# Filter bias written by ScalarE, output normalisation on GpSimd, and a new order around the shift in a pipelined graph kernel

## The chip, the cores and the metric

The kernel runs on one core of one Trainium2 chip. The metric is the device time of one execution in microseconds (us). TensorE does the matrix products, VectorE, ScalarE and GpSimd the rest, and SyncE issues the DMAs.

## The reference

Two graph layers over 64 graphs of 128 nodes and 128 features, each followed by a residual and a layer norm. Cut to what matters (`ssp(x)` is softplus(x) - ln 2):

```python
f_ij = exp(-0.5 / (widths * widths) * (d_ij[..., None] - offsets) ** 2)      # 20 Gaussians per edge
rcut = 0.5 * (cos(d_ij * (pi / 5.0)) + 1.0) * (d_ij < 5.0)
y = x @ w_in2f
W = ssp(f_ij @ fw1 + fb1) @ fw2 + fb2                                       # filter, fb2 its bias
agg = einsum('bjf,bijf->bif', y, W * rcut[..., None])
x = layernorm(x + ssp(agg @ ow1 + ob1) @ ow2 + ob2)
norm_adj = adj / adj.sum(axis=-1, keepdims=True)
out = einsum('bnf,of->bno', einsum('bnm,bmf->bnf', norm_adj, x), W1) + b1
x = layernorm(x + where(out >= 0, out, 0.01 * out))
```

## The kernel before

The 64 graphs are worked on in 32 pairs. Few edges are shorter than the cutoff, so the filter is computed for 12 slots per node of a pair only (three groups, `g` = 0, 1, 2, of four slots), and the products are scattered to their targets by matmuls against marked matrices `OH`.

All of it is one software pipeline written out by hand. Each engine runs `steps(step)`, and in step `u` each stage works on another pair: `a1` = u+1 (keys and largest values), `a` = u (ranking, gathering, slot values `SV`, cutoff weights `RC`, Gaussians `FT`), `b1` = u-1 (hidden filter layer `H`, `E`, `S`), `b2` = u-2 (filter banks `Wb`, products `P`, scatter into `AG`), `c1` = u-3 (output layer, `AGG`, `L2`, `S2`), `n1` = u-4 (first norm, `Z` to `X1`, then the second layer) and `n2` = u-5 (second norm, `Z2` to `OUT`). The order on an engine is the order of calls in its `step`; between engines there are semaphores only. An engine that waits holds back all that is behind it on that engine.

What the change touches, by engine:

- TensorE. `w_group(n, g)` computes a filter bank: `filter_out` first writes the bias `b2` with a bfloat16 matmul (`b2_rows` against `ones_h`, 512 columns) and then adds four products. Two banks of accumulator memory, `Wb0` and `Wb1`, take turns. `pe_agg2` needs `X1`, `pe_ow2` needs `S2`, `spread` needs `VB`, `pe_out` needs `A2K`.
- VectorE. `times_y(n, g)` makes `P` from a bank, `select` makes `SEL` from what `rank` left in `M`, `v_stats` and `v_moments` give `st` and `mv` of both norms together, `v_shift` gives `shift`, which needs ScalarE's `rstd`.
- ScalarE. `act_rstd` gives `rstd`, `act_norm` applies a norm (`X1` and `OUT`), `hidden_soft` gives `S`, `row_sums` sums the rows of the adjacency `ADN` with an accumulator, `repeat_values` gives `VB`, `aggregate_and_keys` gives `A2K`, `gaussians` gives `SQ` and `FT`.
- GpSimd. In a step: `residual` (`Z2`), `marks` (four of the twelve `OH`), `biased_input` (`XB`), `zero_rows` (`YW0`), and `cutoff`, a chain of small operations from `usq` to `RC`, which waits for the slot values of this step.

The profile calls `Z2` and `Z` both Z, `X1` X, `L2` L, `S2` S, `OUT` OUT; ops on `usq2` read usq.

Of the kernel before, what the change touches and what calls it, by code (L numbers as in the profile page):

```python
# [42 lines left out]
G = 2  # L43
# [5 lines left out]
RING = 3  # L49
# [18 lines left out]
def build(nc, x, xT, adj, adjT, weights, biases, out):  # L68
    ctx = ExitStack()
    with ctx:  # L70
# [158 lines left out]
        oh_pool = sem("oh_pool")  # L229
        flag_v = sem("flag_v")  # L230
# [111 lines left out]
        def _(pool):  # L342
# [55 lines left out]

            def step(u):
# [37 lines left out]
        def _(act):  # L437
# [15 lines left out]

            def keep_rows(n):
# [14 lines left out]

            def row_sums(n):  # L470
                landed(act, loadD, n)
                after(act, s["rn_ready"], n - 1)
                act_rowsum(act, s, n, n % RING)
# [45 lines left out]
            def step(u):  # L519
# [17 lines left out]
                if on(n1):  # L537
                    row_sums(n1)
                if on(u - 1):
                    hidden_exp(u - 1)  # L540
                if on(n1) or on(n2):
                    act_rstd(act, s, norms + 1, 0 if on(n1) else 1, 2 if on(n2) else 1)
                if on(u):
                    overflow_rows(u)
                if on(n1):
                    act_norm(act, s, norms + 1, 0, Z, X1[:, n1 % RING, :], s["x1_ready"])
                if on(u - 1):
                    hidden_soft(u - 1)
# [5 lines left out]
                if on(u):
                    repeat_values(u)
                if on(n2):
                    if n2 >= RING:
                        landed(act, stored, n2 - RING)
                    act_norm(act, s, norms + 1, 1, Z2, OUT[:, n2 % RING, :], s["out_ready"])
# [73 lines left out]
        def _(v):  # L633
# [163 lines left out]
            def step(u):  # L797
# [163 lines left out]
        def mm(o, w, m, start=True, stop=True):  # L961
            return nc.tensor.matmul(o, w, m, start=start, stop=stop)  # L962
# [32 lines left out]
        def _(pe):  # L995
# [219 lines left out]
```

## Time and profile before

| | |
|---|---|
| median of 3 runs | 433.17 us (432.82 to 436.73) |
| the profiled execution | 435.0 us |
| its span, first to last instruction | 433.2 us |
| TensorE matmul | 388.2 us busy, 90% |
| VectorE | 342.0 us busy, 79% |
| ScalarE | 325.7 us busy, 75% |
| GpSimd | 277.2 us busy, 64% |
| mean granted TensorE clock | 0.965 |

The rows below come from this one profiled execution. Busy shares are over the whole span with its start and end; what the steady part looks like is read from the time-ordered views. A row of the timeline may hold several like instructions; the distance from its start to the start of the next row is what it costs its engine, since the printed lengths overlap a little.

### The profile page before, as it was taken

The page shows a single profiled execution, that of the slowest core. Times are in us where ns is not written, and L with a number is a line of the kernel's source. Part 1 is how long each engine was busy: PE and PEld are TensorE (multiplying, and loading weights), DVE is VectorE, ACT ScalarE, POOL GpSimd, SP SyncE. Part 2 cuts the span into 40 slices and gives each one's busy share as a digit, 9 for nine tenths or more (in the row PEclk, how much of TensorE's full clock was granted, in tenths as well). Part 3 has the DMA queues.
Part 4 walks back from the last instruction along what each step waited for, and adds up shares of the span by engine and source line. Part 5 has one row for each costly group of instructions (what it writes and reads, how often), then busy time and mean ns, then how long its engine had stood idle before and what let it go on. Part 6 is the DMA issues. An engine that isn't in the chain of part 4 may idle for free.

```text
span 433.2 us, 11254 instructions
## 1 busy us (share of the span) xinstructions
PE 388.2 (90%) x3120; PEld 347.3 (80%) x3120; DVE 342.0 (79%) x1650; ACT 325.7 (75%) x811; POOL 277.2 (64%) x678
## 2 busy tenths in 40 slices
PE   4689999999999999999999999999999999999732
PEld 3468888798889887888889888898889888899621
DVE  7767888889888888899888888889888888877332
ACT  3566778788888887888888888888888888785452
POOL 0776776667777776667777776667777776674000
PEclk9979999999999999999999999999999999999855
DMA  5101112211112112111221112111121101100000
GB/s 177 49 28 49 49 50 64 59 41 51 61 62 64 47 53 63 51 49 51 63 61 62 42 60 62 62 40 60 51 63 63 53 22 39 51 24 15 12 14 25
DMA packets 23535, 22.31 MB, mean 52 GB/s; under 512 B 2608, under 2 KB 23344, under 8 KB 23472
## 3 DMA queue, kind: packets, MB, share of 16 engines
q1 hardware_dynamic: 23472, 21.58, 16.1%
q8 instruction: 26, 0.43, 0.4%
q14 instruction: 37, 0.30, 0.2%
HBM read 17.38 MB, written 4.19 MB: 50 GB/s over the span
## 4 chain that ended last, share of the span: by engine, by line
PE 40%; DVE 29%; ACT 25%; issue 4%; DMA 0%; DVEq 0%; ACTq 0%; POOLq 0%; POOL 0%; SPq 0%
PE H L962 11%; PE Wb L962 11%; PE AG L962 10%; ACT S L482 9%; DVE P L713 8%; ACT X L423 6%; PE M L962 5%; DVE KEY L744 3%; ACT L L486 3%; ACT S L491 3%; PE M L1072 3%; DVE shift L613 3%; DVE st L603 3%; DVE SEL L777 3%; DVE mv L608 2%
## 5 line engine op out<-in xcount | busy, mean ns | idle before, releaser
L962 PE MATMUL AG<-OH,P 128*128 128x128 f32 x768 | 107.7, 277 | 0.0
L329 POOL TENSOR_SCALAR OH<-KEY,SV,RC 128x128 f32<-128x128 f32 x128 | 104.2, 827 | 0.9 <-POOL RC L396 0.9
L962 PEld LDWEIGHTS Wb<-packed,S 128*128 128x128 f32 x768 | 101.5, 192 | 3.4
L962 PE MATMUL Wb<-packed,S 128*128 128x128 f32 x768 | 101.4, 275 | 0.0
L962 PEld LDWEIGHTS AG<-OH,P 128*128 128x128 f32 x768 | 97.4, 194 | 0.0
L713 DVE TENSOR_TENSOR P<-Wb,YT 128x512 f32<-128x512 f32 x96 | 64.8, 675 | 4.7 <-PE Wb L962 4.7
L777 DVE SCALAR_TENSOR_TENSOR SEL<-M,iota 128x128 f32<-128x128 f32 x64 | 19.8, 351 | 52.5 <-PE M L962 52.5
L329 DVE TENSOR_SCALAR OH<-KEY,SV,RC 128x128 f32<-128x128 f32 x192 | 55.9, 346 | 0.0
L423 ACT ACTIVATE X<-Z,shift,rstd 128x128 f32<-128x128 f32 x64 | 28.1, 486 | 27.7 <-DVE shift L613 27.7
L351 POOL TENSOR_TENSOR Z<-V,X 128x256 f32<-128x256 f32 x32 | 23.3, 728 | 38.1 <-DVE V L630 30.9
L482 ACT ACTIVATE S<-E 128x1536 f32<-128x1536 f32 x32 | 47.0, 1470 | 0.0
L477 ACT ACTIVATE E<-H,packed 128x768 f32<-128x768 f32 x32 | 28.9, 902 | 21.8 <-PE H L962 21.8
L377 POOL TENSOR_TENSOR usq<-SV 128x12 f32<-128x12 f32 x32 | 6.8, 212 | 50.1 <-DVE SV L795 50.1
L962 PE MATMUL H<-packed,S 128*128 128x128 f32 x128 | 23.3, 305 | 16.7 <-ACT S L491 16.6
L962 PE MATMUL Wb<-b_rows,ones_h 128*128 128x512 bf16 x96 | 37.0, 385 | 0.0
L962 PEld LDWEIGHTS H<-packed,S 128*128 128x128 f32 x128 | 17.1, 194 | 22.8 <-ACT S L491 22.8
L387 POOL TENSOR_TENSOR acc<-acc,lines 128x12 f32<-128x12 f32 x96 | 24.0, 250 | 14.7 <-issue 1.3
L603 DVE BATCH_NORM_STATS2 st<-Z 128x6 f32<-128x128 f32 x128 | 30.6, 282 | 1.9 <-POOL Z L351 1.9
L962 PE MATMUL H<-ADJ,X 128*128 128x128 f32 x128 | 23.5, 308 | 8.4 <-ACT X L423 8.4
L962 PE MATMUL H<-FT,packed 20*128 20x384 f32 x256 | 29.7, 533 | 0.0
L371 POOL TENSOR_TENSOR YW<-YT,W_bc 128x256 f32<-128x256 f32 x32 | 23.2, 726 | 9.9 <-DVEq L681 9.9
L624 DVE SCALAR_TENSOR_TENSOR U<-H,rn,rows 128x128 f32<-128x128 f32 x64 | 19.5, 345 | 12.2 <-PE H L962 10.3
(135 smaller groups left out, 947.6 us busy)
## 6 DMA issues: line engine op xcount, KB each, us to landing
ADJ<-in_adjT SPq DMA_DIRECT2D x32, 128.0 KB, 2.1
XT<-in_xT SPq DMA_DIRECT2D x32, 128.0 KB, 2.1
X<-in_x SPq DMA_DIRECT2D x32, 128.0 KB, 2.1
ADN<-in_adj SPq DMA_DIRECT2D x32, 128.0 KB, 2.2
result<-OUT SPq DMA_DIRECT2D x32, 128.0 KB, 1.7
packed<-in_weights SPq DMA_DIRECT2D x1, 256.0 KB, 2.9
rows<-in_biases SPq DMA_DIRECT2D x1, 192.0 KB, 3.3
packed<-in_weights SPq DMA_DIRECT2D x1, 140.0 KB, 2.2
```

What stands on the lines that cost most here:

```text
L329: return eng.tensor_scalar(into, keys, value, w, ALU.is_equal, ALU.mult)
L351: nc.gpsimd.tensor_tensor(Z2[:], V[:], X1[:, n % RING, :], ALU.add).then_inc(s["z2_ready"], 1)
L371: nc.gpsimd.tensor_tensor(YW0[:, n % RING, :, :], YT[:, n % YS, 0:2 * G:2, 0:C], W0_bc[:].unsqueeze(1).broadcast_to([N, G, C]), ALU.mult). ...
L387: nc.gpsimd.tensor_tensor(acc[:], acc[:], lines[:, k, :], ALU.add)
L423: last = nc.scalar.activation(dst[:, g * C:(g + 1) * C], src[:, g * C:(g + 1) * C], ACT.Identity, bias=shift[:, k, g:g + 1], scale=rstd[:, ...
L477: nc.scalar.activation(E[:, 0:2, :], HH[:, 0:2, :], ACT.Exp, bias=FB1)
L482: nc.scalar.activation(S[:, n % RING, :, :], E[:], ACT.Ln, bias=0.5, scale=0.5).then_inc(s["s_ready"], 1)
L603: last = nc.vector.bn_stats(st[:, k, g, :], src[:, g * C:(g + 1) * C])
L624: last = nc.vector.scalar_tensor_tensor(U[:, g * C:(g + 1) * C], T4[:, g, :], rn[:, g:g + 1], bL_bc, ALU.mult, ALU.add)
L713: nc.vector.tensor_tensor(P[:, g, :].rearrange("p (t c) -> p t c", t=PER), Wb[w_bank(n, g)][:].rearrange("p (t c) -> p t c", t=PER), y, AL ...
L777: last = nc.vector.scalar_tensor_tensor(SEL[:, g, :], REACH[:, g, :], END[:, g:g + 1], iota[:], ALU.min, ALU.is_gt)
L962: return nc.tensor.matmul(o, w, m, start=start, stop=stop)
```

## The change

1. **Filter bias.** The bias matmul goes. ScalarE copies the bias, repeated four times, into the bank (`bias_bank`), and TensorE adds its four products to it. The bank for group 2 is written early in a step, after `times_y(b2, 0)` has read the same bank; the banks for groups 0 and 1 of the next pair are written late in a step, ahead of `gaussians`. Four matmuls without use in step 0 now write both banks, and those of step 1 go.
2. **Output norm.** `act_norm` of `OUT` leaves ScalarE. GpSimd applies it with two `tensor_scalar`, between `biased_input` and `zero_rows`. `act_rstd` now also waits for the `OUT` before.
3. **Row sums.** ScalarE's two accumulating passes over `ADN` become one `tensor_reduce` on VectorE.
4. **Order.** ScalarE: `hidden_soft` ahead of `X1`, `repeat_values` ahead of `aggregate_and_keys`. VectorE: `times_y(b2, 0)` and the row sums ahead of `select`, `v_shift` ahead of `without_largest`. TensorE: `scatter(b2, 1)` ahead of `pe_agg2`, `spread` ahead of `pe_ow2` and `pe_out`.

```diff
@@ GpSimd
+            def output(n):
+                pool.wait_ge(s["shift_ready"], n + 2)
+                if n >= RING:
+                    landed(pool, stored, n - RING)
+                for g in range(G):
+                    last = nc.gpsimd.tensor_scalar(OUT[:, n % RING, g * C:(g + 1) * C], Z2[:, g * C:(g + 1) * C],
+                                                   rstd[:, 1, g:g + 1], shift[:, 1, g:g + 1], ALU.mult, ALU.add)
+                last.then_inc(s["out_ready"], 1)
...
                 if on(u - 2):
                     biased_input(u - 2)
+                if on(u - 5):
+                    output(u - 5)
@@ ScalarE
+            def bias_bank(n, g):
+
+                if g == 2:
+                    after(act, p_ready[0], n)
+                else:
+                    after(act, p_ready[g + 1], n - 1)
+                if n == 0:
+                    act.wait_ge(banks_written, 1)
+                    act.wait_ge(c_dma, 32)
+                nc.scalar.copy(Wb[w_bank(n, g)][:].rearrange("p (t c) -> p t c", t=PER),
+                               b2_bc.unsqueeze(1).broadcast_to([N, PER, C])).then_inc(b2_ready[g], 1)
...
-                if on(n1):
-                    row_sums(n1)
+                if on(u - 2) and not late:
+                    bias_bank(u - 2, 2)
...
                 if on(n1) or on(n2):
+                    after(act, s["out_ready"], n2 - 1)
                     act_rstd(act, s, norms + 1, 0 if on(n1) else 1, 2 if on(n2) else 1)
@@ VectorE
+        def v_sums(v, n):
+            landed(v, loadD, n)
+            nc.vector.tensor_reduce(ns[:], pair(ADN[:, n % RING, :]), AX.X, ALU.add).then_inc(s["ns_ready"], 1)
@@ TensorE, w_group
                 after(pe, s["s_ready"], n)
-                if g == 2:
-                    after(pe, p_ready[0], n)
-                else:
-                    after(pe, p_ready[g + 1], n - 1)
-                filter_out(n % RING, g, S, Wb[w_bank(n, g)][:]).then_inc(w_mm[g], 1)
+                after(pe, b2_ready[g], n)
+                for i in range(PER):
+                    last = mm(Wb[w_bank(n, g)][:, i * C:(i + 1) * C], S[:, n % RING, i, g * N:(g + 1) * N], fw2s,
+                              start=False, stop=True, skip=True)
+                last.then_inc(w_mm[g], 1)
@@ TensorE, end of a step
-                if u < 2:
-                    keep_warm(4)
+                if u == 0:
+                    keep_warm(4).then_inc(banks_written, 1)
```

ScalarE, one whole step before, from the exponentials of the hidden layer (`E`) to the row sums of the next step:

```order
L477 ACTIVATE E<-H,packed 128x768 [waits h_mm]
...
L416 ACTIVATE lnv<-mv,cols 128x4 [waits mv_ready]
...
L506 COPY YT<-M 128x2x146 [waits gather_mm]
L423 ACTIVATE X1<-Z,shift,rstd 128x128 [waits shift_ready]
...
L482 ACTIVATE S<-E 128x1536 [waits e_ready]
L486 ACTIVATE L2,news<-H,packed 128x256 [waits ow1_mm]
L491 ACTIVATE S2<-L2 128x256 [waits e2_ready,ow2_mm]
L502 COPY A2K<-H 128x512 [waits oh_ready1,keys_mm,a2_mm]
L511 COPY VB<-SV 128x384 [waits bcast_mm,slots_ready]
L423 ACTIVATE OUT<-Z2,shift,rstd 128x128 [waits shift_ready,stored2]
...
L515 ACTIVATE SQ<-M,packed 128x384 [waits bcast_mm]
...
L429 ACTIVATE scrap,ns<-ADN 128x128 [waits rn_ready,loadD1]
```

The same stretch of ScalarE after the change:

```order
L476 COPY Wb0<-rows 128x512 [waits p_ready0]
L497 ACTIVATE E<-H,packed 128x768 [waits h_mm]
...
L429 ACTIVATE lnv<-mv,cols 128x4 [waits mv_ready,out_ready]
...
L526 COPY YT<-M 128x2x146 [waits gather_mm]
L502 ACTIVATE S<-E 128x1536 [waits e_ready]
L436 ACTIVATE X1<-Z,shift,rstd 128x128 [waits shift_ready]
...
L511 ACTIVATE S2<-L2 128x256 [waits e2_ready,ow2_mm]
L531 COPY VB<-SV 128x384 [waits bcast_mm,slots_ready]
L522 COPY A2K<-H 128x512 [waits oh_ready1,keys_mm,a2_mm]
L476 COPY Wb1<-rows 128x512 [waits p_ready1]
L476 COPY Wb0<-rows 128x512 [waits p_ready2]
L535 ACTIVATE SQ<-M,packed 128x384 [waits bcast_mm]
```

S now stands ahead of X1, VB ahead of A2K, two bias copies ahead of SQ, and one ahead of E where the row sums were.

GpSimd before, around `biased_input` (`XB`) of a full step:

```order
L396 TENSOR_TENSOR RC<-acc,live 128x12 [waits oh_ready1,oh_ready0]
L351 TENSOR_TENSOR Z2<-V,X1 128x256 [waits out_ready,x1_ready,v_ready]
L329 TENSOR_SCALAR OH<-KEY,SV,RC 128x128 [waits scat_mm2,rc_ready]
L329 TENSOR_SCALAR OH<-KEY,SV,RC 128x128 x3
L363 TENSOR_TENSOR XB<-X,rows 128x256 [waits z_ready,loadX0]
L371 TENSOR_TENSOR YW0<-YT,W0_bc 128x256 [waits y_ready,agg_mm]
L377 TENSOR_TENSOR usq<-SV 128x12 [waits slots_ready]
```

And after:

```order
L398 TENSOR_TENSOR RC<-acc,live 128x12 [waits oh_ready1,oh_ready0]
L353 TENSOR_TENSOR Z2<-V,X1 128x256 [waits out_ready,x1_ready,v_ready]
L331 TENSOR_SCALAR OH<-KEY,SV,RC 128x128 [waits scat_mm2,rc_ready]
L331 TENSOR_SCALAR OH<-KEY,SV,RC 128x128 x3
L365 TENSOR_TENSOR XB<-X,rows 128x256 [waits z_ready,loadX0]
L406 TENSOR_SCALAR OUT<-Z2,rstd,shift 128x128 [waits stored0,shift_ready]
L406 TENSOR_SCALAR OUT<-Z2,rstd,shift 128x128
L373 TENSOR_TENSOR YW0<-YT,W0_bc 128x256 [waits y_ready,agg_mm]
L379 TENSOR_TENSOR usq<-SV 128x12 [waits slots_ready]
```

Two `tensor_scalar` on OUT came in, with a wait for the shift, and YW0 and the whole cutoff chain stand behind them.

TensorE before, from the scatter of group 1 to the first bank of the next step:

```order
L962 MATMUL AG<-OH,P 128x128 [waits p_ready1,oh_ready1,m0_ready,yw0_ready]
...
L962 MATMUL H<-packed,S2 128x128 [waits s2_ready]
...
L962 MATMUL H<-packed,A2K 128x128 [waits ka_ready]
...
L1072 MATMUL M<-ident,VB 128x128 [waits vb_ready,yo_ready]
...
L962 MATMUL M<-packed,XT 128x128 [waits sq_ready,loadA5]
...
L962 MATMUL Wb1<-b2_rows,ones_h 128x512 [waits p_ready1,s_ready]
L962 MATMUL Wb1<-packed,S 128x128 x4
```

And after:

```order
L990 MATMUL AG<-OH,P 128x128 [waits p_ready1,oh_ready1,m0_ready,yw0_ready]
...
L990 MATMUL H<-ADJ,X1 128x128 [waits x1_ready]
...
L1101 MATMUL M<-ident,VB 128x128 [waits vb_ready,yo_ready]
...
L990 MATMUL H<-packed,S2 128x128 [waits s2_ready]
...
L990 MATMUL H<-packed,A2K 128x128 [waits ka_ready]
...
L990 MATMUL M<-packed,XT 128x128 [waits sq_ready,loadA3]
...
L990 MATMUL Wb1<-packed,S 128x128 [waits b2_ready0,s_ready]
```

The product with X1 now comes after the scatter of group 1, the spread of VB ahead of the products with S2 and A2K, and the bias matmul is gone.

## Rows read from the trace of the kernel before

**Rows 1.** The page's chain that ended last: shares of the span by engine.

```profile
PE 40%; DVE 29%; ACT 25%; issue 4%; DMA 0%; DVEq 0%; ACTq 0%; POOLq 0%; POOL 0%; SPq 0%
```

**Rows 2.** Timeline of GpSimd: start, length, engine, line, operation, count [idle before, releaser].

```profile
67.14 0.21 POOL L377 TENSOR_TENSOR usq<-SV 128x12 f32<-128x12 f32 x1 [1.74 <-DVE SV L795]
...
250.31 0.21 POOL L377 TENSOR_TENSOR usq<-SV 128x12 f32<-128x12 f32 x1 [1.75 <-DVE SV L795]
...
256.12 3.18 POOL L329 TENSOR_SCALAR OH<-KEY,SV,RC 128x128 f32<-128x128 f32 x4
...
259.96 0.72 POOL L371 TENSOR_TENSOR YW<-YT,W_bc 128x256 f32<-128x256 f32 x1
262.44 0.21 POOL L377 TENSOR_TENSOR usq<-SV 128x12 f32<-128x12 f32 x1 [1.75 <-DVE SV L795]
...
383.45 0.27 POOL L377 TENSOR_TENSOR usq<-SV 128x12 f32<-128x12 f32 x1 [1.39 <-DVE SV L795]
```

**Rows 3.** Timeline of TensorE, one steady step.

```profile
251.88 0.71 PE L962 MATMUL H<-packed,S 128*128 128x128 f32 x4 [0.51 <-ACT S L491]
...
254.79 0.38 PE L962 MATMUL Wb<-b_rows,ones_h 128*128 128x512 bf16 x1
255.01 1.05 PE L962 MATMUL Wb<-packed,S 128*128 128x128 f32 x8
```

**Rows 4.** Timeline of VectorE, the same step.

```profile
256.33 0.62 DVE L777 SCALAR_TENSOR_TENSOR SEL<-M,iota 128x128 f32<-128x128 f32 x2 [1.60 <-PE M L962]
...
257.00 0.68 DVE L713 TENSOR_TENSOR P<-Wb,YT 128x512 f32<-128x512 f32 x1
257.59 0.47 DVE L603 BATCH_NORM_STATS2 st<-Z 128x6 f32<-128x128 f32 x2
...
260.33 0.38 DVE L613 SCALAR_TENSOR_TENSOR shift<-mv,rstd 128x4 f32<-128x4 f32 x1
```

**Rows 5.** Timeline of ScalarE, the same step.

```profile
250.77 0.45 ACT L486 ACTIVATE L<-H,packed 128x256 f32<-128x256 f32 x1
...
251.73 0.57 ACT L502 COPY A2K<-H 128x512 f32<-128x512 f32 x1
252.20 0.51 ACT L511 COPY VB<-SV 128x384 f32<-128x384 f32 x1
...
257.21 0.90 ACT L477 ACTIVATE E<-H,packed 128x768 f32<-128x768 f32 x1 [0.59 <-PE H L962]
...
258.96 0.30 ACT L416 ACTIVATE lnv<-mv,cols 128x4 f32<-128x4 f32 x1
...
259.44 0.39 ACT L506 COPY YT<-M 128x292 f32<-128x292 f32 x1
260.74 0.88 ACT L423 ACTIVATE X<-Z,shift,rstd 128x128 f32<-128x128 f32 x2 [0.92 <-DVE shift L613]
261.53 1.47 ACT L482 ACTIVATE S<-E 128x1536 f32<-128x1536 f32 x1
```

**Rows 6.** Groups by line and shape: count | busy us, mean ns of one | idle before.

```profile
L429 ACT ACTIVATE scrap<-ADN 128x128 f32<-128x128 f32 x64 | 19.1, 306 | 0.0
...
L603 DVE BATCH_NORM_STATS2 st<-Z 128x6 f32<-128x128 f32 x128 | 30.6, 282 | 1.9 <-POOL Z L351 1.9
...
L382 POOL TENSOR_SCALAR lines<-usq 128x12 f32<-128x12 f32 x96 | 19.5, 203 | 6.3
...
L764 DVE TENSOR_REDUCE cnt<-over 128x2 bf16<-128x22 f32 x32 | 5.2, 162 | 0.0
```

**Rows 7.** Instructions on OH: count, ns min/median/max, first and last start.

```profile
L329 POOL TENSOR_SCALAR OH<-KEY,SV,RC x128: 787/800/1182, 18.2 to 391.6; 128x128 f32<-128x128 f32 x128
```

**Rows 8.** Timelines at the ends: TensorE, step 1 and tail; VectorE, tail.

```profile
23.77 1.91 PE L962 MATMUL Wb<-ones_h 128*128 128x512 bf16 x4
...
405.30 0.71 PE L962 MATMUL H<-ADJ,X 128*128 128x128 f32 x4 [1.44 <-ACT X L423]
...
429.07 0.16 DVE L613 SCALAR_TENSOR_TENSOR shift<-mv,rstd 128x2 f32<-128x2 f32 x1 [0.64 <-ACT rstd L418]
```

More of the change, by code:

```diff
@@ L229, in build @@
         oh_pool = sem("oh_pool")
+        b2_ready = [sem(f"b2_ready{g}") for g in range(GROUPS)]
+        banks_written = sem("banks_written")
         flag_v = sem("flag_v")
@@ L468, in negative @@
                                      accum_out=news[:, 0:1]).then_inc(s["neg_ready"], 1)
[L470 to L473, printed above, removed]
             def hidden_exp(n):
@@ L528, in step @@
                     after(act, s["flags_ready"], u)
+                if on(u - 2) and late:
+                    bias_bank(u - 2, 2)
                 if on(u - 3) and late:
@@ L536, in step @@
                     w0_soft()
-                if on(n1):
-                    row_sums(n1)
+                if on(u - 2) and not late:
+                    bias_bank(u - 2, 2)
                 if on(u - 1):
@@ L544, in step @@
                     overflow_rows(u)
+                if on(u - 1):
+                    hidden_soft(u - 1)
                 if on(n1):
                     act_norm(act, s, norms + 1, 0, Z, X1[:, n1 % RING, :], s["x1_ready"])
-                if on(u - 1):
-                    hidden_soft(u - 1)
                 if on(u - 3) and not late:
@@ L551, in step @@
                     soft_log(u - 3)
+                if on(u):
+                    repeat_values(u)
                 if on(u) or on(n1):
                     aggregate_and_keys(u)
[L554 to L559, printed above, removed]
+                if on(u - 1):
+                    bias_bank(u - 1, 0)
+                    bias_bank(u - 1, 1)
                 if on(u):
@@ L812, in step @@
                     last = v_stats(Z, 0)
+                if on(b2):
+                    times_y(b2, 0)
+                if on(n1):
+                    v_sums(v, n1)
                 if on(a):
                     select(a)
-                if on(b2):
-                    times_y(b2, 0)
                 if on(n2):
@@ L838, in step @@
                     times_y(b2, 1)
+                if on(n1) or on(n2):
+                    v_shift(v, s, norms + 1, k0, k1)
                 if on(a1):
                     without_largest(a1)
-                if on(n1) or on(n2):
-                    v_shift(v, s, norms + 1, k0, k1)
                 if u == -1:
@@ L958, in _, with mm @@
                 v.nop()
-        def mm(o, w, m, start=True, stop=True):
-            return nc.tensor.matmul(o, w, m, start=start, stop=stop)
+        def mm(o, w, m, start=True, stop=True, skip=False):
+            return nc.tensor.matmul(o, w, m, start=start, stop=stop, skip_group_check=skip)
         def pe_ow1(pe, q, n):
@@ L999, in keep_warm @@
             def keep_warm(count):
-                for _ in range(count):
-                    mm(Wb[1][:], ones_h[:], ones_h[:].unsqueeze(1).broadcast_to([N, PER, N]))
+                for k in range(count):
+                    last = mm(Wb[k % 2][:], ones_h[:], ones_h[:].unsqueeze(1).broadcast_to([N, PER, N]))
+                return last
             def w0_out():
@@ L1122, in step @@
                     scatter(b2, 1)
+                if on(n1):
+                    pe_agg2(pe, s, n1, n1 % RING, n1 % LOADS)
+                if on(a):
+                    spread(a)
                 if on(c1) and not late:
```

4 lines of the change are left out of this document (removed).

## The prediction

> **What bounds the kernel now.** I read the page's chain first [rows 1]: no single engine owns the end. TensorE has 40% of it, VectorE 29%, ScalarE 25%, GpSimd nothing. Then the pace: GpSimd takes the slot values once a step, so its starts on `usq` count the steps. From 67.14 to 383.45 there are 26 steps [rows 2], (383.45 - 67.14) / 26 = 12.17 us each, and a quiet one takes 262.44 - 250.31 = 12.13. Before 67.14 the pipeline fills, after 383.45 it drains, some 50 us.
>
> Inside a step a loop runs through three engines. TensorE starts the product with S2 at 251.88, after 0.51 of waiting for ScalarE [rows 3]; it works on until the ranking, for which VectorE sat idle 1.60, and VectorE makes SEL at 256.33 [rows 4]; 4.0 us later, at 260.33, it gets to `shift`; ScalarE waited 0.92 for that, makes X1 at 260.74, then S at 261.53 [rows 5], then L2 and S2, and the next product with S2 starts 12.13 after the first. In us: 4.45 to SEL, 4.4 to X1, 3.3 back to TensorE. So the pace is the length of this loop. The engines' own work is less: TensorE 12.13 - 0.51 = 11.6 at most, VectorE 12.13 - 1.60 = 10.5, ScalarE, which also waits 0.59 for the hidden layer, about 10.6. GpSimd waits 1.75 for the slot values [rows 2], so it needs 12.13 - 1.75 = 10.38, the small gaps within its cutoff chain included. It is off the chain with little in hand.
>
> **The change part by part, per full step.**
>
> *Bias matmul.* From its start to that of the first product: 255.01 - 254.79 = 0.22 [rows 3], three times a step, so 0.66 off TensorE, of which one 0.22 lies in the loop ahead of SEL. ScalarE pays with three copies of 128x512; the nearest row is A2K of the same shape, 252.20 - 251.73 = 0.47 in distance [rows 5], so 1.4. It gives back the row sums, two passes of 0.31 and their accumulator reads [rows 6], about 0.6, and OUT, two halves like those of X1 (261.53 - 260.74 = 0.79). Net zero, if a copy into a bank costs what one out of it does; bounds 0.3 to 0.7 each, -0.5 to +0.7 a step. The copy for group 2 waits for `times_y(b2, 0)`, and the exponentials E are queued behind it; that product is done about 1.7 us into the step, and E waits for the hidden layer until about 2.2 anyway, so this costs nothing as long as the product with Y comes first on VectorE.
>
> *Row sums on VectorE.* One reduction of 128x256. Nearest rows: a reduction of 22 columns takes 0.16, the statistics of 128 columns 0.28 [rows 6]; two of these would be 0.47 in distance. I take 0.3, bounds 0.2 to 0.5. It stands in the 1.60 idle ahead of SEL, with 0.59 for `times_y(b2, 0)` (257.59 - 257.00 [rows 4]).
>
> *The order.* I lay the new loop out from the start of bank 0 on TensorE, with distances between starts from rows 3 to 5. Bank 0 is done after 1.05; product with Y 0.59; row sums 0.30; SEL and its two small followers 257.00 - 256.33 = 0.67; then from the statistics of Z2 to the logarithm on ScalarE 258.96 - 257.59 = 1.37. That is 3.98. ScalarE: 259.44 - 258.96 = 0.48 for `rstd`, 0.30 for the overflow rows, S 1.37 (its 1.47 less the usual 0.1 of overlap), X1 0.79, L2 and S2 251.73 - 250.77 = 0.96, VB 0.51: 8.39. S now fills the wait for `shift`, which moves up ahead of the match-replace and is there at about 5.3, before S ends at 6.1. TensorE then spreads VB and goes on to the end of the step; the same pieces took 254.79 - 251.88 = 2.91 [rows 3]. Sum 11.30 for the loop, 0.87 less than 12.17. TensorE's own work falls to 10.96 at most, VectorE's rises to about 10.8. The new wait is TensorE's for VB, some 0.7 us.
>
> *Output norm on GpSimd.* Two `tensor_scalar` of 128x128 with multiply and add, and both scalars from a column. The trace has no such row. From above: the same shape with compare and multiply, 0.80 each, 0.787 at least [rows 2, 7]. From below: multiply and add on 12 columns, 0.20 [rows 6]. Between them, `tensor_tensor` of 128x256 takes 0.72 [rows 2], which makes 0.36 for 128 columns with two inputs read. I take 0.45 each, nearer to the row of the same arithmetic than to that of the same shape, because the comparison is what the dear row has beside it; this is the weakest step. GpSimd then needs 10.38 + 0.90 = 11.28 a step. The wait for `shift` costs it nothing: after Z2 it has four marks (3.18) and XB to do, 3.9 us, and the way from Z2 through statistics and `rstd` to `shift` is about 2.6. Behind the wait stand YW0 and the cutoff chain; both are used a step later.
>
> The Trainium skill (GPSIMD Engine Reference, Performance versus the Vector engine) gives about 1.8 cycles an element for a tight loop at 1.2 GHz and dearer bodies for comparisons; by an estimate from that page the two would take some 0.8 together and the sum would hardly move. Its Engine selection table speaks against the move, elementwise multiply and add belong on VectorE; no run here shows this operation on GpSimd yet.
>
> *A busier GpSimd beside VectorE.* `shift` takes 0.38 at 260.33, while GpSimd runs YW0 until 260.68 [rows 2, 4], and 0.16 in the tail when GpSimd is idle [rows 8]. So VectorE can be held for some 0.2. Were OUT to hold one more such instruction a step, VectorE would need 11.0, still under 11.3.
>
> The Trainium skill (SBUF — State Buffer, Who interferes with whom) says a VectorE instruction with two inputs in SBUF contends with a GpSimd one that reads SBUF; the `shift` rows agree. By that rule the loop would be up to 0.2 longer, 5 us in all; without it, nothing.
>
> So a full step takes 11.3 by the loop and 11.3 by GpSimd. I add 0.05 for two limits so close: 11.35. Saved: 26 x (12.165 - 11.35) = 21.2.
>
> *Ends.* Steps 2 to 4 have the bias matmuls and no output norm: up to 0.66 each, I take 1.5 together. In step 1 the 1.91 of idle matmuls [rows 8] goes and two bias copies come ahead of the Gaussians, 0.9: I take 0.5 off, bounds 0 and 1. In the tail six bias matmuls go, 1.3; TensorE's wait of 1.44 for X1 [rows 8] is filled by the scatter that now stands ahead, 1.1; two sets of row sums at 0.6 leave ScalarE's path, 1.2; the last OUT costs as much as before. That is 3.6. Together 5.6.
>
> Sum: 435.0 - 21.2 - 5.6 = 408.2 on the profiled execution, whose time is 1.8 over the median of the runs shown; against that median 406.4. I say 407. A measurement of this kernel tells about 1% from no change.
>
> **The rivals.**
>
> *OUT costs what the marks cost.* 10.38 + 2 x 0.80 = 11.98, the loop's 11.3 is hidden and GpSimd sets the pace at 12.0. For it: same instruction, same shape, same scalars from columns. Against it: the cheap row of the same arithmetic. 26 x 0.165 = 4.3, with the ends (0.7 less for the last OUT) 9.2: 424. Chance 0.30.
>
> *Slower: OUT above 1.07 each.* The dearest mark took 1.18 [rows 7]. Then 10.38 + 2.36 = 12.74, 26 x 0.575 = 15 lost, 5 won at the ends: 443. It turns at (12.17 - 10.38) / 2 = 0.89 for the pace, 0.99 with the ends, 1.07 for 1% slower. For it: both scalars are read from columns that other engines wrote just before. Against it: the median of the marks is 0.80. Chance 0.07.
>
> *A later X1 takes it back.* S ahead of X1 delays the product with X1, A2K, the second layer, V and Z2 on GpSimd, and the statistics of Z2 stand in the loop. By my layout Z2 is there at about 2.1 and wanted at 2.7; if the small waits add up to 1 us more, the step is 11.8: 26 x 0.365 + 5.6 = 15 won, 418. Chance 0.13.
>
> *The wait for VB is not there.* If ScalarE runs 0.7 earlier than laid out and OUT costs 0.2 each, TensorE and VectorE set 10.8: 26 x 1.365 + 5.6 = 41, 392. Chance 0.07.
>
> **How the numbers follow.** The forecast keeps 0.43, 402 to 413 by the bounds of its terms. A range of 400 to 427 holds the forecast, the first rival and the late X1, 0.86 together, and leaves out 0.07 at either end. Faster by over 1% (below 428.8): the forecast, the early case, most of the late X1 and of the dear OUT, 0.85. Within 1%: OUT at 0.85 to 1.0 or a late X1 on top of it, 0.08. Slower: 0.07.
>
> **What the changed profile would show.** Two GpSimd rows on OUT: 0.45 each is the forecast, 0.8 the first rival. Starts on `usq` 11.35 apart. GpSimd's wait ahead of `usq` near 0. ScalarE's wait for `shift` gone. A wait of TensorE for VB of some 0.7. `Wb` copies of 0.57 printed length. If the wait ahead of `usq` stays long while the step is short, the loop and not GpSimd is the bound; if E waits for `times_y(b2, 0)`, the early bias copy has a price that I put at nothing.

## The result and the profile after

The changed kernel takes 421.11 us (median of 4, 420.42 to 422.98) against 434.95 (4 runs, 432.82 to 437.71) for the kernel before in the same session: ratio 0.9697, 95% interval 0.9652 to 0.9743. So it is 3.0% faster, where 6% was forecast. The profiled execution took 420.42 us, with a span of 418.6, against 435.0 before: 14.6 us won.

The pace comes first. The slot values are taken on `usq` at these times (GpSimd; start, length, engine, line, operation, count [idle before, releaser]):

```profile
242.03 0.90 POOL L406 TENSOR_SCALAR OUT<-Z,rstd,shift 128x128 f32<-128x128 f32 x2
242.90 0.72 POOL L373 TENSOR_TENSOR YW<-YT,W_bc 128x256 f32<-128x256 f32 x1
243.90 0.21 POOL L379 TENSOR_TENSOR usq<-SV 128x12 f32<-128x12 f32 x1 [0.28 <-DVE SV L821]
...
255.70 0.21 POOL L379 TENSOR_TENSOR usq<-SV 128x12 f32<-128x12 f32 x1 [0.28 <-DVE SV L821]
```

A step is 255.70 - 243.90 = 11.80 instead of 12.13 [rows 2]; over the 26 steps from 66.67 to 373.31 the mean is 11.79, so 26 x (12.165 - 11.79) = 9.7 us come from the steps and 14.6 - 9.7 = 4.9 from the ends. GpSimd now waits 0.28 for the slot values instead of 1.75: its own work fills 11.5 of the 11.8. It still waits, so it isn't what sets the pace.

The groups of two of the moved operations (count | busy us, mean ns of one | idle before):

```profile
L476 ACT COPY Wb<-rows 128x512 f32<-128x512 f32 x96 | 54.4, 591 | 21.1 <-DVE P L739 21.1
...
L406 POOL TENSOR_SCALAR OUT<-Z,rstd,shift 128x128 f32<-128x128 f32 x64 | 28.9, 460 | 10.3 <-DVE shift L635 10.3
```

OUT costs 0.46 each, not the 0.80 of the marks [rows 7]. Its 10.3 us of waiting for `shift` are four waits at the ends (the longest 4.4), none in a quiet step. The row sums print 0.41.

Now VectorE in the same view. Its small operations from `mask` to the last sum into SV make the slot values; they are called slot operations from here on. The last two rows are from the middle of the next step:

```profile
242.07 0.17 DVE L810 TENSOR_TENSOR mask<-YT,place 128x22 f32<-128x22 f32 x1
242.16 0.36 DVE L814 COPY SV<-YT 128x8 f32<-128x8 f32 x1
242.43 0.16 DVE L815 COPY SV<-YT 128x2 f32<-128x2 f32 x1
...
242.60 0.36 DVE L782 TENSOR_SCALAR over<-top 128x22 f32<-128x22 f32 x1
242.87 0.80 DVE L784 TENSOR_TENSOR first<-top 128x32 f32<-128x32 f32 x1
243.59 0.15 DVE L785 COPY news<-top 128x2 f32<-128x2 f32 x1
243.66 0.16 DVE L821 TENSOR_REDUCE SV<-picked 128x2 f32<-128x22 f32 x1
...
248.41 0.69 DVE L739 TENSOR_TENSOR P<-Wb,YT 128x512 f32<-128x512 f32 x1 [0.36 <-PE Wb L990]
...
252.18 0.15 DVE L635 SCALAR_TENSOR_TENSOR shift<-mv,rstd 128x4 f32<-128x4 f32 x1
```

The row to look at is `first`, a comparison of 32 columns that prints 0.80 us. The same instruction before, by groups over the stretch from 150 to 350 us:

```profile
L613 DVE SCALAR_TENSOR_TENSOR shift<-mv,rstd 128x4 f32<-128x4 f32 x17 | 7.1, 420 | 0.0
...
L758 DVE TENSOR_TENSOR first<-top 128x32 f32<-128x32 f32 x17 | 3.0, 178 | 0.0
```

and after, in the same view and stretch:

```profile
L784 DVE TENSOR_TENSOR first<-top 128x32 f32<-128x32 f32 x17 | 13.2, 777 | 0.0
...
L814 DVE COPY SV<-YT 128x8 f32<-128x8 f32 x17 | 5.9, 346 | 0.0
L782 DVE TENSOR_SCALAR over<-top 128x22 f32<-128x22 f32 x17 | 5.9, 345 | 0.0
```

`first` ends at 243.67, and YW0 on GpSimd, which started within 0.03 us of it, at 243.62: VectorE was held until GpSimd had done. The copy into SV and `over` run beside the two OUT instructions and are each 0.19 longer than before; they too end with the GpSimd instruction beside them (242.16 + 0.36 = 242.52 and 242.60 + 0.36 = 242.96, where the two OUT, 0.90 from 242.03 on, end at about 242.48 and 242.93). By distances between starts the three cost 0.20 + 0.19 + 0.62 = 1.0 us. `shift`, which was held in the kernel before, no longer is (0.15): it has moved away from YW0.

ScalarE and TensorE around the slot values, one step each. ScalarE:

```profile
241.73 0.87 ACT L436 ACTIVATE X<-Z,shift,rstd 128x128 f32<-128x128 f32 x2
...
243.86 0.51 ACT L531 COPY VB<-SV 128x384 f32<-128x384 f32 x1 [0.30 <-DVE SV L821]
...
249.14 0.59 ACT L476 COPY Wb<-rows 128x512 f32<-128x512 f32 x1 [0.56 <-DVE P L739]
249.66 0.89 ACT L497 ACTIVATE E<-H,packed 128x768 f32<-128x768 f32 x1
```

TensorE:

```profile
244.51 0.52 PE L1101 MATMUL M<-ident,VB 128*128 128x128 f32 x3 [1.03 <-ACT VB L531]
...
247.32 1.06 PE L990 MATMUL Wb<-packed,S 128*128 128x128 f32 x8
```

The waits for `shift` ahead of X1 (0.92) and of E for the hidden layer (0.59) are gone [rows 5], and there are new ones: ScalarE's 0.30 ahead of VB, TensorE's 1.03 for VB. Both end on VectorE's slot values. The loop can be read off in distances: bank 0 starts on TensorE at 247.32, VectorE takes it at 248.41 (1.09; the 0.36 ahead of that is its only wait in a step) and works on until the slot values are there, at 243.66 + 0.16 = 243.82 and so one step later at 255.62 (7.2); VB and the spread follow 244.51 - 243.82 = 0.69 later, and bank 0 again 247.32 - 244.51 = 2.81 after that. 1.09 + 7.2 + 0.69 + 2.81 = 11.8, the step. Of this 1.0 is hold; without it, 10.8, less than GpSimd's 11.5 and the forecast's other loop, 11.3.

### The profile page after: what moved, and what is told of

Read it like the earlier page. It is cut to its first block and busy times, and to the rows that moved or that the text cites. A ratio compares the mean times of both kernels' runs of the same rounds, so it can differ in the third digit from the quotient of the medians.

```text
span 418.6 us, 11060 instructions
## 1 busy us (share of the span) xinstructions
PE 359.9 (86%) x3020; PEld 326.6 (78%) x3020; DVE 368.7 (88%) x1682; ACT 330.3 (79%) x715; POOL 309.4 (74%) x742
## 5 line engine op out<-in xcount | busy, mean ns | idle before, releaser
L990 PEld LDWEIGHTS Wb<-packed,S 128*128 128x128 f32 x768 | 94.1, 193 | 16.9 <-issue 16.9
L331 POOL TENSOR_SCALAR OH<-KEY,SV,RC 128x128 f32<-128x128 f32 x128 | 106.0, 839 | 0.9 <-POOL RC L398 0.9
L990 PE MATMUL Wb<-packed,S 128*128 128x128 f32 x768 | 105.3, 281 | 0.0
L476 ACT COPY Wb<-rows 128x512 f32<-128x512 f32 x96 | 54.4, 591 | 21.1 <-DVE P L739 21.1
L1101 PE MATMUL M<-ident,VB 128*128 128x128 f32 x96 | 17.3, 291 | 31.5 <-ACT VB L531 31.5
L1101 PEld LDWEIGHTS M<-ident,VB 128*128 128x128 f32 x96 | 10.3, 145 | 36.9 <-issue 36.9
L406 POOL TENSOR_SCALAR OUT<-Z,rstd,shift 128x128 f32<-128x128 f32 x64 | 28.9, 460 | 10.3 <-DVE shift L635 10.3
L389 POOL TENSOR_TENSOR acc<-acc,lines 128x12 f32<-128x12 f32 x96 | 20.6, 215 | 14.1 <-issue 0.4
L497 ACT ACTIVATE E<-H,packed 128x768 f32<-128x768 f32 x32 | 28.6, 895 | 1.0 <-PE H L990 1.0
L498 ACT ACTIVATE E<-H,packed 128x768 f32<-128x768 f32 x32 | 28.5, 892 | 0.0
L392 POOL TENSOR_TENSOR acc<-acc,usq 128x12 f32<-128x12 f32 x64 | 19.4, 303 | 9.4 <-issue 0.4
```

Source lines behind the costliest of these rows:

```text
L331: return eng.tensor_scalar(into, keys, value, w, ALU.is_equal, ALU.mult)
L406: last = nc.gpsimd.tensor_scalar(OUT[:, n % RING, g * C:(g + 1) * C], Z2[:, g * C:(g + 1) * C], rstd[:, 1, g:g + 1], shift[:, 1, g:g + 1], ...
L476: nc.scalar.copy(Wb[w_bank(n, g)][:].rearrange("p (t c) -> p t c", t=PER), b2_bc.unsqueeze(1).broadcast_to([N, PER, C])).then_inc(b2_ready ...
L497: nc.scalar.activation(E[:, 0:2, :], HH[:, 0:2, :], ACT.Exp, bias=FB1)
L498: nc.scalar.activation(E[:, 2:PER, :], HH[:, 2:PER, :], ACT.Exp, bias=FB1).then_inc(s["e_ready"], 1)
L990: return nc.tensor.matmul(o, w, m, start=start, stop=stop, skip_group_check=skip)
```

## The experiments

Ratios are to the kernel before on the same chip, with their 95% interval. The quiet step is the usual distance of starts on `usq`. The theory was that GpSimd's work beside VectorE's slot operations holds these up, and that the hold of 1.0 us, in the loop, took what was missing. The rivals were that another part of the change (OUT on GpSimd as such, the bias copies with the row sums, the order) had cost it.

**YW0 cut to 4 columns a group.** After the third pair YW0 makes 4 columns a group instead of 128, and one spare `tensor_scalar` of 128x128 fills GpSimd's time; part of YW0 is left out from then on.

```diff
+                w = C if n < RING else 4
-                nc.gpsimd.tensor_tensor(YW0[:, n % RING, :, :], YT[:, n % YS, 0:2 * G:2, 0:C],
...
+                nc.gpsimd.tensor_tensor(YW0[:, n % RING, :, 0:w], YT[:, n % YS, 0:2 * G:2, 0:w],
...
+                if n >= RING:
+                    nc.gpsimd.tensor_scalar(scrap[:, 0:N], iota[:], part[:, 0:1], part[:, 0:1], ALU.mult, ALU.add)
```

> The changed kernel, but from the fourth pair on GpSimd forms only the first 4 of 128 columns of YW0 (the rest stays that of an earlier pair) and then runs one tensor_scalar of 128x128 on data that nobody needs. So GpSimd's work stays almost as long (0.72 becomes some 0.2 + 0.45), but the long instruction with two inputs in SBUF is gone from the place ahead of the cutoff chain. Theory of the hold: VectorE's small operations for the slot values are held up by GpSimd's YW; the operation named first falls from 0.78 to 0.18 to 0.4, the slot values come 0.4 to 0.6 earlier, and the step falls from 11.81 to the 11.4 to 11.5 that GpSimd itself needs; ratio to before 0.945. Rival, GpSimd's own work sets the pace: the step stays at 11.75, ratio 0.968.

Measured: 411.52 us, 0.9482 (0.9441 to 0.9523); quiet step 11.40. By groups, as above:

```profile
L817 DVE COPY SV<-YT 128x8 f32<-128x8 f32 x17 | 5.8, 344 | 0.0
...
L787 DVE TENSOR_TENSOR first<-top 128x32 f32<-128x32 f32 x17 | 3.3, 194 | 0.0
```

`first` is short again while the 0.2 beside OUT stay, and GpSimd runs without a wait ahead of `usq`. So YW0's hold of 0.6 is what kept the step at 11.8; with it gone, the step is the forecast's 11.35 within 0.05. GpSimd has nearly as much to do as in the changed kernel (from YW0 to `usq` 0.62 instead of 0.68 where nothing waits), so the time doesn't come from lighter work there.

**YW0 and XB after the first mark.** All work stays, in another order on GpSimd.

```diff
-                    marks(u - 1)
+                    marks(u - 1, 0, 1)
+                if on(u):
+                    zero_rows(u)
                 if on(u - 2):
                     biased_input(u - 2)
+                if on(u - 1):
+                    marks(u - 1, 1, 4)
                 if on(u - 5):
                     output(u - 5)
                 if on(u):
-                    zero_rows(u)
                     cutoff(u)
```

> The changed kernel with GpSimd's YW0 and XB placed after the first of its four marks, so that both run while VectorE has no instruction with two inputs in SBUF, and with OUT last ahead of the cutoff chain. Nothing is left out. Theory of the hold: the operation named first falls below 0.4, the step to 11.5, ratio to before 0.945 to 0.95. Rival, GpSimd's own work or the bias copies set the pace: the step stays at 11.8, ratio 0.97. A second rival: the hold only moves to KEY (0.41 now), which then takes up to 0.7 more, and the step stays.

Measured: 427.56 us, 0.9849 (0.9818 to 0.9879); quiet step 11.95. The slot operations are short (`first` 177 ns), but this stands early in the step:

```profile
245.71 0.92 POOL L366 TENSOR_TENSOR XB<-X,rows 128x256 f32<-128x256 f32 x1
245.95 0.82 DVE L763 TENSOR_SCALAR M<-ADJ 128x256 f32<-128x256 f32 x1
...
247.15 0.30 ACT L433 ACTIVATE lnv<-mv,cols 128x4 f32<-128x4 f32 x1 [0.58 <-DVE mv L634]
```

The hold has moved onto M0 (the row `M<-ADJ`, 0.29 in the changed kernel), ahead of the moments of the norms, and ScalarE waits 0.58 for these. There it lies in the loop through `rstd`, S and X1, which is the longer one, and costs more than where it was. So the 0.945 to 0.95 that was expected was missed. What came is the expectation's second rival, a hold that only moves, on M0 instead of KEY.

**YW0 and XB after the third mark**, so that they run beside the match-replace and the product with Y; the same edit with `marks(u - 1, 0, 3)` and `marks(u - 1, 3, 4)`.

> The changed kernel with GpSimd's YW0 and XB after the third of its four marks, with the fourth mark and OUT last ahead of the cutoff chain. In the run with both after the first mark they held VectorE's M0 (0.82 for 0.28) and the step became 11.95. Here they should fall on shift at the most, which has some 0.9 to spare, since X1 waits for S. Theory of the hold: M0 0.29, first 0.18 to 0.4, step 11.4 to 11.55, ratio to before 0.945 to 0.955. If the place of these two instructions isn't what matters, the step stays at 11.8 to 11.95.

Measured: 412.07 us, 0.9459 (0.9408 to 0.951); quiet step 11.40 in the mean. `first` prints 181 ns on average, and what is still held beside the last mark and OUT (`mask` 320, SV 269, `picked` 231) is 0.1 to 0.2 each. The amount of work on every engine is that of the changed kernel; the order on GpSimd alone is worth 2.4% (0.9459 / 0.9697 = 0.9755, give or take 0.7% by the two intervals).

**Slot values ahead of the comparison on VectorE.** Nothing is taken from either engine; only what VectorE does while YW0 runs is something that nobody waits for soon.

```diff
-                if on(a1):
-                    compare(a1)
...
                     slot_values(a1)
+                if on(a1):
+                    compare(a1)
```

> The changed kernel with one swap on VectorE: the last slot value is summed ahead of the three small operations over, first and news of the next pair. Nothing is left out. In the changed kernel first is held 0.6 by GpSimd's YW0 and over 0.2 by OUT, and both stand ahead of the slot values, for which the copy VB, TensorE's spread and GpSimd's cutoff chain wait. If the loop through the slot values sets the pace, they come 0.8 to 1.0 earlier and the step falls to the 11.5 that GpSimd needs, ratio to before 0.945 to 0.955. If VectorE's busy time (11.45 a step, the hold included) or GpSimd's sets it through something else, the step falls little, 11.7, ratio 0.965.

Measured: 410.64 us, 0.9438 (0.9382 to 0.9494); quiet step 11.40. This is the shortest time of all the kernels here, though the noise doesn't part it from the run with both after the third mark: 5.6% under the kernel before and, by the two ratios, 2.7% under the changed one (0.9438 / 0.9697 = 0.9733). All engines, the same place:

```profile
249.12 0.17 DVE L821 TENSOR_REDUCE SV<-picked 128x2 f32<-128x22 f32 x1
...
249.29 0.78 DVE L784 TENSOR_TENSOR first<-top 128x32 f32<-128x32 f32 x1
249.29 0.72 POOL L373 TENSOR_TENSOR YW<-YT,W_bc 128x256 f32<-128x256 f32 x1
...
249.97 0.21 POOL L379 TENSOR_TENSOR usq<-SV 128x12 f32<-128x12 f32 x1
...
250.50 0.52 PE L1101 MATMUL M<-ident,VB 128*128 128x128 f32 x3 [0.62 <-ACT VB L531]
```

`first` is held as long as in the changed kernel (0.78), but the last sum into SV now starts 0.17 ahead of it instead of 0.79 behind it. GpSimd goes from YW0 to `usq` without a wait, and TensorE's wait for VB is 0.62, the 0.7 of the forecast. The hold costs by its place, not only by its length.

**OUT back on ScalarE**, the rest as changed.

```diff
-                if on(u - 5):
-                    output(u - 5)
...
+                if on(n2):
...
+                    act_norm(act, s, norms + 1, 1, Z2, OUT[:, n2 % RING, :], s["out_ready"])
```

> The changed kernel with the output normalisation back on ScalarE, behind A2K and ahead of the two bias copies; all else as changed. Theory of the hold: GpSimd has 0.9 less work, but YW0 now falls on the mask and the first slot copies and still holds them up to 0.5; ScalarE's square of the Gaussians comes 0.8 later and with it the next input product; step 11.4 to 11.9, ratio 0.955 to 0.975. Rival, GpSimd's work sets the pace of the changed kernel: step near 11.1, ratio 0.93.

Measured: 422.21 us, 0.9717 (0.9678 to 0.9756); quiet step 11.84 (11.75 and 11.92 in turn). From its waits (total us, times, longest):

```profile
DVE P L740 <- PE Wb L991: 45.6, 38, 3.1
...
PE M L991 <- ACT SQ L533: 7.7, 28, 1.3
```

Nothing is held here (`first` 183 ns, `mask` 172), against the expectation, which saw YW0 hold `mask` and the first copies. GpSimd waits 0.94 and 1.70 in turn, and the time is that of the changed kernel all the same: ScalarE now has both the bias copies and OUT, and TensorE waits for its SQ, VectorE for the banks. The two kernels are equally fast for different reasons. In this order, OUT on ScalarE beside the bias copies costs as much as the hold that OUT on GpSimd brings; no other order with OUT on ScalarE beside all three copies was run.

**Bias on TensorE again**, the rest as changed.

```diff
-                    bias_bank(u - 2, 2)
...
-                    bias_bank(u - 1, 0)
-                    bias_bank(u - 1, 1)
...
-                after(pe, b2_ready[g], n)
...
+                filter_out(n % RING, g, S, Wb[w_bank(n, g)][:]).then_inc(w_mm[g], 1)
```

> The changed kernel with the bias matmul back on TensorE and no bias copies on ScalarE; order, row sums and OUT as changed. If the loop through the slot values sets the pace, the bias matmul lies in it once, 0.22: step 12.0, ratio 0.985; the other two lie beside the wait for VB. If the bias copies on ScalarE (0.59 each, and 0.56 of waiting ahead of the early one) are what ate the gain: step at or below 11.8, ratio 0.96 to 0.97.

Measured: 427.89 us, 0.9878 (0.9832 to 0.9924); quiet step 12.01, by 0.2 longer than changed, which is one bias matmul of 0.22 [rows 3] in the loop. By groups, `over` is now the one that is held longest:

```profile
L775 DVE TENSOR_SCALAR over<-top 128x22 f32<-128x22 f32 x17 | 12.4, 727 | 0.0
```

In distances the slot operations are held about 1.0 in all, as in the changed kernel, so the bias matmul is what differs in the loop. ScalarE, without the copies, waits 39.8 us in all for the hidden layer: what they take is spare time there.

**The order alone.** Bias on TensorE, OUT and row sums on ScalarE as before; only the orders of the changed kernel stay (X1, S, VB and the scatter, `times_y(b2, 0)`, `v_shift`), and the idle matmuls of step 1 stay away.

```diff
-                    output(u - 5)
...
-                    bias_bank(u - 2, 2)
...
+                    act_rowsum(act, s, n1, n1 % RING)
...
+                    act_norm(act, s, norms + 1, 1, Z2, OUT[:, n2 % RING, :], s["out_ready"])
...
-                    v_sums(v, n1)
```

> The order of the changed kernel alone: S ahead of X1, VB ahead of A2K, the product with Y ahead of SEL, shift ahead of the match-replace, scatter 1 and the spread earlier. Bias matmul on TensorE, OUT and row sums on ScalarE as before. By the loop of the prediction: 11.30 plus one bias matmul 0.22 less the row sums 0.32 on VectorE, 11.2; but ScalarE now has row sums and OUT again. If the order alone brings the gain, ratio 0.95; if ScalarE's longer way to the square of the Gaussians sets the pace, as with OUT on ScalarE, the step is 11.8 to 12.0, ratio 0.98 to 0.99.

Measured: 413.61 us, 0.9501 (0.9444 to 0.9557); quiet step 11.42. This alone gives 5.0%, more than the whole change. Its slot operations, VectorE and GpSimd, and ScalarE's VB behind them:

```profile
249.99 0.73 POOL L373 TENSOR_TENSOR YW<-YT,W_bc 128x256 f32<-128x256 f32 x1
...
250.61 0.17 DVE L808 TENSOR_TENSOR mask<-YT,place 128x22 f32<-128x22 f32 x1
...
251.02 0.18 DVE L782 TENSOR_TENSOR first<-top 128x32 f32<-128x32 f32 x1
...
251.43 0.21 POOL L379 TENSOR_TENSOR usq<-SV 128x12 f32<-128x12 f32 x1 [0.71 <-DVE SV L819]
...
251.88 0.49 ACT L529 COPY VB<-SV 128x384 f32<-128x384 f32 x1
```

Without OUT ahead of it YW0 stands beside the last product with Y (whose second input is in a bank) and ends at 250.72, when `mask` has just begun; none of the slot operations is held. VB starts as soon as S2 has been made, without a wait for the slot values: the loop through S, X1 and VB is what is left. The three moves of work between engines together take 2% back (0.970 against 0.950), and that is the hold that comes with them, 11.80 against 11.42 a step. Without the hold the moves win next to nothing in a step either: 11.40 in the run with the slot values first.

**The order alone, slot values first**: the two edits together.

> The order of the changed kernel alone, with the slot values summed ahead of over, first and news. In the run of the order alone no small operation was held (first 0.18), so if the swap helps the changed kernel only by taking the hold off the loop, it brings nothing or little here: the values come 0.26 earlier, but TensorE waits for VB only 0.25; step 11.42 to 11.3, ratio 0.945 to 0.950. If the swap is worth 2.5% whatever GpSimd does: ratio 0.925.

Measured: 412.73 us, 0.9535 (0.9506 to 0.9563), quiet step 11.42. So a gain from the swap whatever GpSimd does is ruled out. The run can't say more than that: VB follows S2 without a wait in both kernels, so slot values that are ready earlier shorten no wait. That the swap's worth in the changed kernel is the hold's place rests on the rows there, and on the run with both after the third mark, which reaches the same 11.40 without the swap.

**Spare work on GpSimd, in the kernel before.** There are two such runs. In one, two `tensor_tensor` of 128x256 stand behind YW0, on data that nobody reads:

```diff
+                    for spare in (g_rc, g_k):
+                        nc.gpsimd.tensor_tensor(pair(spare[:]), iota[:].unsqueeze(1).broadcast_to([N, G, N]), ident[:].unsqueeze(1).broadcast_to([N, G, N]), ALU.mult)
```

> The kernel before with two more tensor_tensor of 128x256 on GpSimd, on data that nobody needs, between YW0 and the cutoff chain. They fit in the 1.75 that GpSimd waits there; the second runs while VectorE makes the slot values. Theory of the hold: mask, the first of VectorE's small operations with two inputs in SBUF, takes 0.5 to 0.7 instead of 0.17. The step stays at 12.13 within 0.1, because in the kernel before nothing on the chain waits for the slot values. Rival, no hold: mask stays at 0.17.

Measured: 446.01 us, 1.0247 (1.0195 to 1.0298); quiet step 12.39. GpSimd and VectorE:

```profile
242.32 0.72 POOL L371 TENSOR_TENSOR YW<-YT,W_bc 128x256 f32<-128x256 f32 x1
242.33 0.74 DVE L790 COPY SV<-YT 128x8 f32<-128x8 f32 x1
242.99 0.78 DVE L791 COPY SV<-YT 128x2 f32<-128x2 f32 x1
243.01 0.73 POOL L409 TENSOR_TENSOR g_rc<-iota,ident 128x256 f32<-128x256 f32 x1
243.68 0.80 DVE L793 TENSOR_TENSOR picked<-YT,mask 128x22 f32<-128x22 f32 x1
243.70 0.74 POOL L409 TENSOR_TENSOR g_k<-iota,ident 128x256 f32<-128x256 f32 x1
```

The hold is made at will: each `tensor_tensor` on GpSimd holds one small VectorE instruction to its own end, 0.66 + 0.69 + 0.72 in distance, where 0.07, 0.07 and 0.09 are usual, so 1.8 us in all. `mask`, which was expected to be caught, takes its usual 0.17; the two copies and `picked` are caught instead. The time was forecast too low: I had let VectorE's idle 1.60 ahead of SEL [rows 4] swallow all of it, and the statistics of Z2 then waited 0.42 for GpSimd as well.

The Trainium skill (SBUF — State Buffer, Who interferes with whom) names copies among the VectorE instructions that can take the port pair shared with GpSimd, and says that the one that issues first has it for its whole instruction while the other fully blocks; the first copy, which starts 0.01 after the `tensor_tensor` and takes 0.74, agrees. The second prints its start 0.02 ahead of the `tensor_tensor` that it ends with, too close to tell from the rows which of the two issued first.

In the other run three spare `tensor_scalar` of 128x128 stand at the same place, each of the length of an OUT.

> The kernel before with three more tensor_scalar of 128x128 on GpSimd (multiply and add, both scalars from a column, the operation that normalises OUT in the changed kernel), on data that nobody needs, between YW0 and the cutoff chain; they read one tensor each and take 0.45 each. With two more tensor_tensor there, two copies of 8 and 2 columns and picked took 0.74 to 0.80 each and the step grew to 12.39. Theory, it is instructions with two inputs in SBUF on GpSimd's side that hold for their whole length: each small VectorE operation takes at most 0.2 more, 0.4 to 0.6 in all, the step stays at 12.15, ratio 1.00. Rival, any GpSimd instruction holds for its length: copies and picked take 0.4 to 0.5 each, but over three instructions, 1.0 in all, ratio 1.01.

Measured: 427.19 us, 0.9852 (0.9821 to 0.9883), quiet step 11.86: 1.5% less time than before, with 1.4 us more work on GpSimd. No theory of mine had that. GpSimd and VectorE, all from one step:

```profile
244.63 0.15 DVE L615 SCALAR_TENSOR_TENSOR shift<-mv,rstd 128x4 f32<-128x4 f32 x1
...
245.73 0.73 POOL L371 TENSOR_TENSOR YW<-YT,W_bc 128x256 f32<-128x256 f32 x1
245.85 0.65 DVE L786 TENSOR_TENSOR mask<-YT,place 128x22 f32<-128x22 f32 x1
...
246.45 0.46 POOL L409 TENSOR_SCALAR g_rc<-iota,part 128x128 f32<-128x128 f32 x1
246.56 0.37 DVE L793 TENSOR_TENSOR picked<-YT,mask 128x22 f32<-128x22 f32 x1
...
247.75 0.20 POOL L377 TENSOR_TENSOR usq<-SV 128x12 f32<-128x12 f32 x1
```

GpSimd, without a wait now, is later relative to VectorE. YW0 has slid off `shift` (0.15 instead of 0.38 [rows 4]) onto `mask` (0.65 instead of 0.17). `shift` lay in the old loop, `mask` does not: the step is shorter by 0.27, of which 0.22 lies between the starts of `shift` and X1 (0.19 instead of 0.41) and the other 0.05 between SEL and `shift`. Beside the `tensor_scalar` a small instruction is 0.2 longer (`picked` 0.37), as beside OUT. The expectation had that size right but took it for another kind of hold, and the rows don't bear that out: `picked` starts 0.11 into the spare `tensor_scalar` and ends with it (246.93 and 246.91). It is the same hold, to the end of an instruction that is shorter.

**OUT split**, half on ScalarE and half on GpSimd, on top of the slot values first.

```diff
+                nc.gpsimd.tensor_scalar(OUT[:, n % RING, C:2 * C], Z2[:, C:2 * C],
+                                        rstd[:, 1, 1:2], shift[:, 1, 1:2], ALU.mult, ALU.add).then_inc(s["out_ready"], 1)
...
+                    nc.scalar.activation(OUT[:, n2 % RING, 0:C], Z2[:, 0:C], ACT.Identity,
+                                         bias=shift[:, 1, 0:1], scale=rstd[:, 1, 0:1]).then_inc(half_ready, 1)
```

> The changed kernel with the swap of the slot values, and with OUT split: graph 1 of a pair on GpSimd, graph 0 on ScalarE between A2K and the bias copies. Nothing is left out. With the swap alone GpSimd runs without a gap, 11.40 a step. If it sets the pace, 0.45 less work on it brings the step to 11.0 to 11.1, ratio 0.925 to 0.93. If the loop through ScalarE (S, X1, L2, S2, VB and TensorE's spread, 11.3 by the prediction's sum) is as near as that sum says, the step stays at 11.3, ratio 0.94.

Measured: 411.94 us, 0.9505 (0.9479 to 0.9531); quiet step 11.49. GpSimd has slack again (GpSimd, TensorE, ScalarE):

```profile
250.16 0.25 POOL L382 TENSOR_TENSOR usq<-SV 128x12 f32<-128x12 f32 x1 [0.56 <-DVE SV L828]
...
251.31 0.52 PE L1108 MATMUL M<-ident,VB 128*128 128x128 f32 x3 [0.62 <-ACT VB L532]
...
254.22 1.06 PE L997 MATMUL Wb<-packed,S 128*128 128x128 f32 x8
...
258.29 0.30 ACT L430 ACTIVATE lnv<-mv,cols 128x4 f32<-128x4 f32 x1
```

Yet nothing is won, and the rows say why. From the start of bank 0 to the logarithm it is 258.29 - 254.22 = 4.07, from there to the next spread of VB 251.31 + 11.49 - 258.29 = 4.51, and from the spread to bank 0 again 254.22 - 251.31 = 2.91: together 11.49, the step. VB has no wait for the slot values in this loop. It is the loop through `rstd`, S, X1 and VB that the forecast laid out as 3.98 + 4.41 + 2.91 = 11.30. With the slot values first the same three distances are 4.07, 4.51 and 2.82, which makes the 11.40 there. So this loop is the next limit behind the hold, 0.1 longer than it was taken to be.

## Why the prediction was off: right steps and the one that failed

- **OUT on GpSimd**: 0.45 in distance, taken 0.45. The rival "OUT costs what the marks cost" is out (0.46 printed against its 0.80), and with it the one on the slower side; by an estimate from the Trainium skill (GPSIMD Engine Reference, Performance versus the Vector engine) the pair would take some 0.8, and 0.90 was measured. The estimate sets the page's 1.8 cycles at 1.2 GHz for 128 elements, 0.19, on top of the 0.20 that 12 columns take [rows 6]. Its wait for `shift` cost nothing in a quiet step, as said.
- **GpSimd's step** of 11.28 and the sum of 11.35: with the hold out of the loop the step is 11.40 in three kernels made in three ways (YW0 cut, YW0 and XB earlier, slot values first). GpSimd waits for nothing in these, so its own work comes to 11.40 at the most; that half of OUT off it wins nothing shows that the loop of 11.40 is as near a limit.
- **Bias**: one bias matmul lies in the loop (12.01 with it, 11.80 without). The copies are 0.59 printed and 0.52 in distance, 0.05 above the 0.47 taken and inside the bounds. The early one has 0.56 of waiting ahead of it for `times_y(b2, 0)`, which stands where E's 0.59 for the hidden layer stood. From the start of that product to the logarithm it is 2.98 with the copy (slot values first) and 2.99 without (bias on TensorE): no price, as said. Row sums: 0.33 in distance, taken 0.30.
- **Ends**: 4.9 us, taken 5.6.
- **The failed step** is "A busier GpSimd beside VectorE". It saw the mechanism in the `shift` rows, priced it at some 0.2 us a step, and tested that against VectorE's own work ("VectorE would need 11.0, still under 11.3"). Measured were 1.0 us, 0.6 of it on one instruction of 0.18. Two things went wrong. The size was taken from the one instance before (0.38 - 0.16), which began halfway through YW0; what a GpSimd instruction of 0.72 can hold is nearly its whole length. And the place was never asked for: OUT ahead of YW0 moves YW0 to within 0.03 us of `first`, in the stretch between bank 0 and the slot values, in which VectorE has no gap and which ends in VB. That second loop (10.8 without the hold) was not laid out; "The order" followed only the one through `rstd`, S and X1. The measured step of 11.8 is that loop, 1.0 of it hold.
- **The price of it**: 11.79 - 11.40 = 0.4 a step, 10 us over 26 steps. The profiled execution of the kernel with the slot values first takes 410.84, where the forecast's sum was 408.2: 2.6 more, 1.5 of it in 26 steps of 11.41 instead of 11.35 and 1.1 at the ends. The rest of the miss is the hold.
- **A later X1 takes it back**, the rival nearest in time (418), isn't what happened: X1 follows S without a wait, and the moments aren't late until YW0 and XB are put there by hand.

Shown is that the hold's place sets the step (same work in four orders: 0.970, 0.944, 0.946, 0.985). Left open is why `mask` slips through where the copy of 8 columns beside it is held, or which instruction is caught in general: in most rows it is the one that runs when the GpSimd instruction begins or the next, but `shift` in the kernel before was caught 0.37 after YW0 had begun, with a match-replace started in between. Also open is how the ScalarE side of OUT's return splits between bias copies and row sums; no kernel moved the row sums alone.

## What to carry to other kernels

Before work goes to GpSimd, lay its new timetable beside VectorE's and see which small instructions stand beside its long ones; a VectorE instruction there may last until the GpSimd one ends. Count that once in every loop that passes through VectorE, also those with slack today, and if it can't be avoided, let it fall on something that is wanted late: here summing the last slot value ahead of three small neighbours on VectorE was worth 2.7% of the time. And time a new order by itself, as it can be worth more than the moves of work that come with it.

## What the runs showed of the hardware

- A VectorE instruction that is caught beside a GpSimd `tensor_tensor` of 128x256 (0.72 us) lasts until its end: `first` 0.18 to 0.80, copies of 8 and 2 columns 0.16 to 0.74 and 0.78, `over` 0.17 to 0.73 on average, M0 of 128x256 0.29 to 0.82. The GpSimd side shows its cost too: XB 0.92 instead of 0.73 where it held M0. Not every one is caught: `mask` began 0.11 before the end of YW0 in the order alone and took its usual 0.17.
- Beside a GpSimd `tensor_scalar` of 128x128 (0.45 us) the same instructions are 0.2 longer. They start 0.11 to 0.15 into it and end with it, within 0.04, so the hold is the same and only what is left to hold is shorter.
- Three spare instructions on GpSimd, 1.35 us a step, made the kernel before 1.5% faster, by shifting which VectorE instruction is held.
- `tensor_scalar` on GpSimd, 128x128 with two scalars from columns: multiply and add 0.45, compare and multiply 0.80.
